# Order of transfers in SyncE's queue of a fused scan and feed-forward kernel

**Profile.** How to read it: one execution, slowest core, us unless ns; L and a number is a source line. 1 busy time by engine, 2 the same in 40 slices (tenths; PEclk the granted TensorE clock), 3 DMA queues, 4 the chain that set the end, 5 groups by cost and what they waited for, 6 DMA issues and landing times.

```text
span 4376.4 us, 71715 instructions; the slowest of 8 cores (4344.1 to 4376.4 us)
## 1 busy us (share of the span) xinstructions
PE 4010.4 (92%) x20096; PEld 1942.9 (44%) x20096; DVE 3845.5 (88%) x3353; ACT 2612.6 (60%) x4677; POOL 3884.5 (89%) x3102
## 2 busy tenths in 40 slices
PE   3776776699999999999999999999999999999999
PEld 2333333245544445444544445444454445544444
DVE  3886686689999999999999999899999999999997
ACT  4997776666546665466545665466654765545543
POOL 2998897689988999899989999899998999989997
PEclk8999998899999999999999999999999999999999
DMA  6997999977888778877788778877788777786776
GB/s 202 293 273 215 271 297 303 269 176 181 206 235 203 182 176 231 218 196 182 190 233 224 182 181 199 244 198 178 189 224 223 196 175 199 206 213 154 169 191 168
DMA packets 620362, 924.12 MB, mean 211 GB/s; under 512 B 109216, under 2 KB 371648, under 8 KB 615360
## 3 DMA queue, kind: packets, MB, share of 16 engines
q1 hardware_dynamic: 553872, 681.97, 51.3%
q0 software_dynamic: 64512, 234.91, 28.9%
q10 hardware_dynamic: 1584, 2.65, 0.2%
HBM read 566.78 MB, written 117.70 MB: 156 GB/s over the span
## 4 chain that ended last, share of the span: by engine, by line
PE 42%; DVE 17%; DMA 14%; issue 13%; POOL 8%; ACT 5%; SPq 1%; DVEq 1%; ACTq 0%; POOLq 0%
PE ps_f L685 37%; DVE ps_h L539 14%; POOL Bu L524 5%; DMA acc<-w_t 5%; DMA zf<-scr_z 4%; PE ps_z L612 2%; DMA ld<-w 2%; ACT wr L642 2%; DVE w_t L573 2%; SPq L158 1%; POOL acc L594 1%; DMA scr_w<-wr 1%; ACT ps_h L516 1%; PE ps_m L427 1%; PE ps_z L713 1%
## 5 line engine op out<-in xcount | busy, mean ns | idle before, releaser
L524 POOL TENSOR_TENSOR Bu<-u,bct 128x512 f32<-128x512 f32 x2048 | 2377.0, 1202 | 172.6 <-DVE ps_h L539 137.4
L685 PE MATMUL ps_f<-xn,wr 128*128 128x512 bf16 x8192 | 1860.4, 385 | 156.4 <-ACT st L550 59.7
L685 PE MATMUL ps_f<-hid,wr 128*128 128x512 bf16 x8192 | 1860.0, 385 | 128.8 <-ACT wr L642 86.9
L539 DVE TENSOR_TENSOR_SCAN ps_h<-ps_h,st,Bu 128x512 f32<-128x512 f32 x1536 | 1902.9, 1276 | 51.9 <-POOL Bu L524 44.5
L516 ACT ACTIVATE ps_h<-delta,negA 128x512 f32<-128x512 f32 x2048 | 1331.2, 682 | 511.7 <-DVE w_t L573 315.8
L685 PEld LDWEIGHTS ps_f<-xn,wr 128*128 128x128 fp8e4 x8192 | 795.3, 99 | 1160.5 <-issue 283.1
L685 PEld LDWEIGHTS ps_f<-hid,wr 128*128 128x128 fp8e4 x8192 | 805.1, 99 | 1090.1 <-issue 206.9
L573 DVE TENSOR_TENSOR w_t<-ps_h,bct 128x1024 f32<-128x1024 f32 x768 | 940.5, 1225 | 87.1 <-DVE ps_h L539 6.3
L586 POOL TENSOR_TENSOR acc<-acc,w_t 128x1024 f32<-128x1024 f32 x320 | 752.7, 2352 | 32.1 <-DVE w_t L573 16.4
L539 DVE TENSOR_TENSOR_SCAN ps_h<-ps_h,Bu 128x512 f32<-128x512 f32 x512 | 602.9, 1216 | 114.8 <-POOL Bu L524 72.2
L550 ACT COPY st<-ps_h 128x2 f32<-128x2 f32 x768 | 119.8, 156 | 924.4 <-DVE w_t L573 623.0
(11 more groups left out here) (65 smaller groups left out, 1301.6 us busy)
## 6 DMA issues: line engine op xcount, KB each, us to landing
acc<-w_t POOLq DMA_DIRECT2D x448, 512.0 KB, 6.6
wr<-scr_w SPq DMA_DIRECT2D x896, 256.0 KB, 4.2
ld<-w SPq DMA_DIRECT2D x140, 512.0 KB, 7.9
ld<-x SPq DMA_DIRECT2D x99, 512.0 KB, 5.2
scr_w<-wr SPq DMA_DIRECT2D x128, 256.0 KB, 9.2
xz<-x SPq DMA_DIRECT2D x128, 256.0 KB, 6.4
scr_z<-xz SPq DMA_DIRECT2D x128, 256.0 KB, 5.8
zf<-scr_z SPq DMA_DIRECT2D x128, 256.0 KB, 6.0
```

The lines of the kernel that those rows point to most:

```text
L524: tk["Bu", g] = done(POOL.tensor_tensor(Bu[:, b * TT:(b + 1) * TT], u_t[:, :], bct[:, n * TT:(n + 1) * TT], ALU.mult), s_pool)
L539: tk["scan", g] = done(DVE.tensor_tensor_scan(h, h, Bu[:, b * TT:(b + 1) * TT], first, ALU.mult, ALU.add), s_dve)
L685: ins = PE.matmul(ps_f[:, b * 512:(b + 1) * 512], W[:, i * 128:(i + 1) * 128], rhs, start=(i == 0 and (up or q == 0)), stop=(i == 15 and ( ...
```

**Timings so far.**

| item | value |
|---|---|
| time, median of 3 runs (lowest to highest) | 4375.13 us (4367.62 to 4671.36) |
| profiled execution: its time | 4377.53 us |
| profiled execution: span of its slowest core | 4376.4 us |
| spans of the 8 cores | 4344.1 to 4376.4 us |
| busy: TensorE / VectorE / ScalarE / GpSimd | 4010.4 / 3845.5 / 2612.6 / 3884.5 us |
| chain that ended last: TensorE / VectorE / DMA / issue | 42% / 17% / 14% / 13% |
| the DMA `zf<-scr_z` in that chain | 4% |
| `zf<-scr_z`, median from issue to landing | 6.0 us |
| `wr<-scr_w`, median from issue to landing | 4.2 us |
| `ld<-w`, median from issue to landing | 7.9 us |
| first stored weights are loaded again at | 837.1 us |

**Task.**

```python
xn = layernorm(x)                                   # x: 16 x 2048 x 2048, float32
delta = softplus(einsum(delta_r, W_dt) + b_dt)      # delta_r, B_mat, C_mat = parts of xn @ W_xproj.T
dA = exp(delta * -exp(A_log)); Bu = delta * B_mat * xn
h = dA_t * h + Bu_t;  y_t = sum_n(h * C_t)          # scan over time, 16 states per channel
attn = y + xn * D_param
hidden = relu(einsum(xn, sign(up_weight)) * up_scale)              # 2048 -> 8192
ffn = einsum(hidden, sign(down_weight)) * down_scale * output_scale  # 8192 -> 2048
out = x + attn + ffn
```

**Patch.** Four positions change, and with them the order in which SP's queue holds its transfers. The loads of float32 weights and of x for the norm go one scan later, the stores of the signs 0.6 of a scan later, and the loads of stored weights 0.9 of a scan later. The load of z goes three scans earlier, but not ahead of 0.2 of a scan behind the place of z's own store. No work is added or removed, and no buffer changes.

```diff
@@ set_jobs
-                at(free[e], load)
+                at(free[e] + 1, load)
                 at(pos, run)
@@ units
             if k == 0:
-                at(p, lambda m=m: w_store(m))
+                at(p + 0.6, lambda m=m: w_store(m))
             else:
-                at(unit_pos(m - NWR) + 1.2, lambda m=m: w_load(m))
+                at(unit_pos(m - NWR) + 2.1, lambda m=m: w_load(m))
             at(p, lambda m=m: unit(m))
@@ output of the feed-forward net
                 at(f_pos, lambda s=s: f_trans(s))
-                at(f_pos - 3, lambda s=s: load_zf(s))
+                at(max(f_pos - 6, 16 * s + 25.2), lambda s=s: load_zf(s))
                 at(f_pos + 2.5, lambda s=s: o_add(s))
```

**Outcome.** Change in run time: -0.5%.

| | before | after |
|---|---|---|
| median of 8 runs | 4378.57 us | 4354.13 us |
| ratio after/before, 95% interval | | 0.995 [0.9929, 0.9971] |
| profiled execution: its time | 4377.53 us | 4348.73 us |
| profiled execution: slowest core | 4376.4 us | 4347.6 us |
| profiled execution: median core | 4350.0 us | 4341.1 us |

The kernel became faster by half a per cent; 4340 us had been forecast, with a range of 4292 to 4385 us. In some executions one die or both run at a lower clock for a while; those over 1.5% longer by it are left out of the ratios, but milder ones, as one of 4420.21 us with the raw loads alone delayed, are in them and pull them up.

The account below looks back on a forecast made before the run. From 1000 us on TensorE was taken to set the pace, idle for only 83 us. From 4375 us, 40 us of its idle time were taken off and 5 us of first-tile loss added: 4340 us, range 4292 to 4385 us.

Parts of the forecast that it names:

- z's lateness was a cost: VectorE's 26 waits for zf, 108.9 us in all, would mostly go with z loaded some 6 us earlier.
- the queue stood up to 8.5 us behind loads of stored weights: SyncE's queue: stops of 8.5 us plus 6.0 us to landing exceed the 11 us z's load stood ahead of use.
- the gain lies where TensorE sets the pace: From 1000 us on, TensorE is busy 3292.97 of 3376 us; the gain there is at most its 83 idle us.
- The path that was to carry the gain: VectorE's waits for zf delay ScalarE's carry copies, for which TensorE waited 81.9 us over the whole run.
- VectorE's slack lets only a part show: From 1000 us on, VectorE is 93 per cent busy, so only part of the 108.9 us shows as time.
- the later weight loads cost little: Stored-weight loads keep near 12 us for a 4.2 us landing; the 23.1 us of waits grow by under 10 us.
- the later raw loads cost 5 us: First tile: raw weight loads one scan later, with three buffers short and 44.1 us already lost, lose 5 us.
- at worst double their waits and slow the kernel to 4420 us: Strongest opposing case: raw loads double their 44.1 us of waits, TensorE's steady part gains nothing, about 4420 us.
- The term of 40 us: From 1000 us on, 40 us come off TensorE's idle time through the earlier load of z.
- the term of 5 us of loss: First tile: 5 us allowed for raw weight loads going back by a scan.

**Why the prediction was right in size and mostly wrong in place.**

The scan's result z is stored and loaded back as `zf`; it is "late" when VectorE waits for this load. The first tile is the stretch up to some 860 us, in which float32 (raw) weights are loaded and turned into signs by ScalarE; later tiles load stored signs. "A core" is the mean over all cores at a granted clock above 0.97 in all runs on one chip; three chips were used, and each gain is against the kernel before on the same chip.

**Main cause.** The gain comes from z being loaded back earlier. With the loads of z moved three scans forward and nothing else changed, the ratio to the kernel before was 0.9949 [0.9931, 0.9967] on one chip and 0.9953 [0.9932, 0.9974] on another, 24.4 and 22.1 us a core; with the whole change it was 0.995 [0.9929, 0.9971]. The three delays of weight transfers alone have a gain too, 0.9967 [0.9952, 0.9982] and 15.2 us a core on the former chip, but they give nothing on top of the moved z that these runs can tell. Part of their effect may go through the same wait: they cut VectorE's time waiting for z in the first tile from 74.4 us to 50 to 56 us (median core), where the moved z cuts it to 12 us.

**That z's lateness was a cost, and that moving it forward removes it: right.** VectorE's wait for z on the slowest core fell from 108.9 to 9.8 us.

**That z was late because the queue stood up to 8.5 us behind loads of stored weights, with 6.0 us for its landing: wrong for most of the wait.** 2197.4 of the 2204.0 us of these stops lie behind 855 us, where the median core waited for z for 21.4 us only. In the first tile, from 450 to 855 us, they came to 6.5 us, 2.9 us at most. There the queue stood for ScalarE's signs, 121.0 us in 54 stops of up to 8.7 us, and z itself took 10.5 us to land (median of 16, up to 18.8 us). From its issue to its use it had 11.3 us before and 15.8 us after the move.

**That the gain lies where TensorE sets the pace: mostly wrong, and this is the step that failed.** The prediction took the waits as spread over the run, and priced 40 us of TensorE's idle time after 1000 us. But 75.9 of the 108.9 us of waiting fell on 16 of the 128 loads, up to 890 us. With these 16 loads alone moved, a core took 15.0 us less (11.6 us on another chip); with the 112 others alone it took 8.3 us less. One view of the waits cut at 890 us would have shown it beforehand. The path that was to carry the gain, ScalarE's carry copies for which TensorE waited, lies in the first tile too: in the median core 64.0 of its 77.3 us fall before 890 us. It did not shrink there but rose, to 107.9 us with the whole change, and behind 890 us it went from 12.3 to 10.4 us.

In the whole change even the 8.3 us don't appear: from scan 512 to 1792 the median core took 2564.6 us before (2569.4 us in a second trace) and 2565.8 us after, while in the three traces with the later loads of z moved and the weights left alone it took 2559.3 to 2561.0 us. What takes them back is probably the later load of stored weights: TensorE waited 17.5 us for them before, 20 us with z alone moved, and 26 us with the delays, alone or in the whole change. No run delays these loads alone, so this is argued and not shown. The delays bring 3 us right after the first tile (scans 320 to 512 in 380.8 us against 384.7, and in 381.5 and 382.1 us with the delays alone).

**That VectorE's slack lets only a part show: right, for another reason.** In the first tile 62 us of waiting for z went (74.4 to 12 us) and a core gained 12 to 15 us. Much of the rest turned into a new wait: ScalarE waited 40 us for raw weights before and about 80 us with z alone moved, and VectorE's wait for ScalarE's next decay factors rose from 43 to between 76 and 82 us. TensorE waited longer for the carry copies before 890 us (102 against 64 us) and about as much less for the signs (113 against 144 us). The transfers were near their limit: from 547 to 855 us the DMA engines were busy for 0.98 of the time before and 0.99 after, at 296 and 299 GB/s. Work that no longer waits for one transfer then arrives sooner at the next. The Trainium skill, "DMA: Bandwidth & Descriptors", section "Issuing engines are not separate DMA queues", says that all transfers run on the same 16 DMA engines and interleave, whoever issues them; the share of 0.98 to 0.99, which counts GpSimd's accumulating transfers with SyncE's, agrees. The Trainium skill, "HBM Reference", section "Specifications (TRN2)", gives each of two busy neighbours an effective 358 GB/s; the 299 GB/s of the trace stay below that, at full engines, and no run here tells why.

**That the later weight loads cost little: right.** The prediction allowed under 10 us more waiting for stored weights. The slowest core shows 23.1 us before and 24.8 us after, the median core 17.5 and 25.8 us behind 890 us.

**That the later raw loads cost 5 us, and at worst double their waits and slow the kernel to 4420 us: the wait doubled, the cost did not come.** ScalarE's wait went from 44.1 to 92.7 us on the slowest core, but z moved alone doubles it as well. Moving the raw loads back alone raised it from 40 to 67 us in the median core, and the time did not rise: a core took 12.9 us less, on one chip, and four of its five runs took 4360.73 to 4365.82 us, against 4365.60 to 4391.66 us for 18 runs of before. The ratio of 0.9999 [0.9958, 1.0041] comes from the fifth run, of 4420.21 us.

**The size.** The sum was 35 us, the medians differ by 24.4 us. The term of 40 us measured 22 to 24 us (z alone moved), of which 8.3 us lie where the term stood; the term of 5 us of loss measured no loss. That the sum came near is in part luck: 12 to 15 us of the gain came out of the first tile, for which the prediction had counted none.

**Still open.** How the delays act isn't settled. Delaying the raw loads alone gave a core 12.9 us, nearly the 15.6 us of all three delays on the same chip, while VectorE's wait for z fell by 6 us only; with it the queue's wait for ScalarE's signs between 450 and 855 us halved, from 117 to 53 us, and with z moved alone it fell to 25 us. So a rival stands: a queue that stops less for ScalarE may be worth as much as z in time. It does not touch the main cause, since z alone gives all of the gain, but it may be part of how z acts in the first tile. Neither the stores' nor the stored loads' delay was run alone.

**What to carry to other kernels.**

Where one queue holds all transfers in a fixed order, a load that waits for nothing should stand far enough ahead of its use for the longest stop in front of it plus its landing time in the busiest stretch, not its median over the run. Cut a wait by stages before pricing it, and the queue's own waits too: here 16 of 128 loads made most of it, in a stage in which the queue waits for another engine than in the rest. And compare the median core stage by stage, since the slowest core of one trace carries 7 to 26 us of its own. A ratio of slowest cores over five runs can hide a gain of 0.3% behind one outlying run; look at the times behind it.

**What the runs showed that had not been expected.**

- SyncE needed longer to issue a transfer where the DMA engines were nearly full. Between 450 and 890 us (DMA share 0.95 before, 0.97 after, core 7) some 290 issues of SyncE took 222 us in all before (0.76 us each, median of the 8 cores), 309 us after (1.05 us each) and 318 us with z alone moved, against 0.53 us each later on in the kernel before, at a share of 0.79. Single issues took up to 8.71 us (before) and 11.10 us (after) on core 7. So part of the time that the queue no longer waited went into issuing. That the full engines are the reason is argued from these shares, not shown.
- One program differs by chip: the kernel before took 4362.6 us a core on one chip and 4353.3 and 4352.7 us on two others, 0.2%, which is almost half of the effect studied here.
- The slowest core is a noisy measure. Cores of one kernel at a clock above 0.97 scatter by 5.4 to 9.3 us (standard deviation), and in the first trace the slowest core lay 26 us above the median core, after the change 7 us.
- Not all transfers go through SyncE's queue: GpSimd issues the 448 accumulating ones itself (512 KB each, 6.6 us to landing in the median), 235 of the 924 MB.
